# Graph network kernel: first stage with four input buffers, constants loaded in two groups, mask stores moved

**Trace summary.** The page is one execution under the profiler, slowest core; times in us unless marked ns, Lnnn a source line. Parts: engine busy times, 40 slices in busy tenths (PEclk is TensorE's granted clock), DMA queues, the critical chain, the costliest instruction groups (busy, mean ns, idle before and its releaser), DMA issues.

```text
span 3235.8 us, 64248 instructions
## 1 busy us (share of the span) xinstructions
PE 2428.2 (75%) x17807; PEld 1889.7 (58%) x17807; DVE 1981.0 (61%) x6068; ACT 820.1 (25%) x1911; POOL 1707.2 (53%) x1779
## 2 busy tenths in 40 slices
PE   7788888887456656566676665767667899999996
PEld 5444544544456555455555544555555588888875
DVE  3488888886655555567788776788888411111222
ACT  3467766775000000001111110111111311111110
POOL 0577666661677777677777757777777000000000
PEclk9899999997786787788888887888888799999998
DMA  6798877882333333334444433443433222332221
GB/s 205 228 274 254 241 238 232 240 235 67 90 110 110 110 109 110 91 108 126 120 127 127 126 100 96 123 121 119 121 109 110 76 98 100 102 101 93 87 93 62
DMA packets 186024, 435.93 MB, mean 135 GB/s; under 512 B 43251, under 2 KB 89705, under 8 KB 185961
## 3 DMA queue, kind: packets, MB, share of 16 engines
q0 software_dynamic: 93184, 272.74, 28.8%
q1 hardware_dynamic: 89178, 159.17, 15.3%
q10 hardware_dynamic: 3600, 3.28, 0.3%
HBM read 390.51 MB, written 44.51 MB: 134 GB/s over the span
## 4 chain that ended last, share of the span: by engine, by line
PE 35%; issue 20%; POOL 17%; DVE 13%; DMA 6%; ACT 4%; DVEq 4%; SPq 2%; POOLq 0%; ACTq 0%
PE banks L1462 18%; POOL gath L787 17%; DVE gath L2003 3%; PE banks L1305 3%; DMA gath<-h_table,idx_slot 3%; PE banks L1364 2%; PE banks L1352 2%; DVE onehot L1793 2%; PE banks L1209 2%; DVE gath L2000 2%; PE banks L1288 1%; PE banks L1239 1%; DVEq L1991 1%; ACT onehot L880 1%; PE banks L1126 1%
## 5 line engine op out<-in xcount | busy, mean ns | idle before, releaser
L787 POOL DMA_INDIRECT gath<-h_table,idx_slot x1248 | 1250.2, 1002 | 371.4 <-issue 344.6
L1305 PE MATMUL banks<-onehot,gath 128*128 128x128 f32 x4992 | 775.7, 324 | 349.4 <-DMA gath<-h_table,idx_slot 321.1
L1305 PEld LDWEIGHTS banks<-onehot,gath 128*128 128x128 f32 x4992 | 744.7, 236 | 396.8 <-DMA gath<-h_table,idx_slot 313.1
L1462 PE MATMUL banks<-gath,misc 128*128 128x256 bf16 x1875 | 515.9, 275 | 0.0
L1462 PE MATMUL banks<-acc,misc 128*128 128x256 bf16 x2500 | 420.3, 276 | 21.9 <-DMA misc<-counts 12.7
L1364 PE MATMUL banks<-gath 128*128 128x400 bf16 x832 | 216.6, 419 | 237.2 <-DVE gath L2003 237.0
L990 ACT ACTIVATE misc<-banks 128x400 f32 x208 | 93.4, 501 | 841.6 <-PE banks L1364 841.6
L2003 DVE TENSOR_SCALAR gath<-w_qkv 128x400 bf16<-128x400 f32 x832 | 292.2, 421 | 0.0
L1364 PEld LDWEIGHTS banks<-gath 128*128 128x128 bf16 x832 | 90.1, 116 | 342.7 <-DVE gath L2003 266.5
L1462 PEld LDWEIGHTS banks<-acc,misc 128*128 128x128 bf16 x2500 | 243.0, 98 | 68.6 <-issue 15.5
L785 POOL DMA_INDIRECT rh<-kv_table,idx_slot x208 | 215.5, 1036 | 100.1 <-issue 54.1
(11 more groups left out here) (225 smaller groups left out, 3237.4 us busy)
## 6 DMA issues: line engine op xcount, KB each, us to landing
misc<-counts SPq DMA_DIRECT2D x75, 800.0 KB, 4.3
counts<-misc SPq DMA_DIRECT2D x26, 800.0 KB
gath<-h_table,idx_slot POOLq DMA_INDIRECT x1248
rh<-in_dst_rows SPq DMA_DIRECT2D x106, 128.0 KB
w_qkv<-in_ef_t SPq DMA_DIRECT2D x106, 128.0 KB
q_win<-q_table SPq DMA_DIRECT2D x210, 64.0 KB
rh<-mask_dram SPq DMA_DIRECT2D x424, 8.0 KB
kv_table<-onehot SPq DMA_DIRECT2D x25, 256.0 KB, 2.2
```

What stands on the lines that cost most here:

```text
L787: pool.indirect_dma_start(row_slot[:, k, t, :], None, source, row_index).then_inc(gath_done[k][t // HALF], 16)
L1305: last = nc.tensor.matmul(banks[:, 3 * k + c, 0:P], row_slot[:, k, t, c * P:(c + 1) * P], onehot[:, k, t, :], start=(t == 0), stop=(t == T ...
L1462: last = nc.tensor.matmul(banks[:, slot, 0:D], c_slot[:, slot, c, :], parts[n % 2][j][:, c, :], start=(c == 0 and j == 0), stop=(c == NB - ...
```

**Starting point.**

| | us |
|---|---|
| median of 3 runs | 3248.29 (3246.89 to 3248.48) |
| span of the profiled execution | 3235.8 |
| PE busy in the span | 2428.2 (75%) |
| PE matmuls of the first stage (L1126), 300 records | 74.0 |
| PE idle before L1126, ended by the input blocks (prod<-in_x_t) | 24.4 |
| first matmul of the first stage starts | 6.52 |
| first matmul of the next stage starts | 112.26 |

**Task.**

```python
def _L0_gnn_ref(h, efeat, src, dst, Wq, Wk, Wv, W1, b1, W2, b2, Wo, bo):
    Q = (h @ Wq).reshape(n, H, HD)
    K = (h @ Wk).reshape(n, H, HD)
    V = (h @ Wv).reshape(n, H, HD)
    score = jnp.einsum('ehd,ehd->eh', Q[dst], K[src]) / np.sqrt(HD)
    score = score + jax.nn.relu(efeat @ W1 + b1) @ W2 + b2
    m = jax.ops.segment_max(score, dst, num_segments=n)
    ex = jnp.exp(score - m[dst])
    denom = jax.ops.segment_sum(ex, dst, num_segments=n)
    alpha = ex / denom[dst]
    out = jax.ops.segment_sum(alpha[:, :, None] * V[src], dst, num_segments=n)
    return out.reshape(n, D) @ Wo + bo
...
x = _layernorm(x + _L0_gnn_ref(x, edge_attr_64, src, dst, ...), axis=-1)
x = _layernorm(x + _L1_gnn_ref(x, edge_index, edge_weight, L1_gnn_W, L1_gnn_b), axis=-1)
x = _layernorm(x + _L2_gnn_ref(x, edge_weight1, L2_gnn_W, L2_gnn_b, src, dst), axis=-1)
x = _layernorm(x + _L3_gnn_ref(x, L3_gnn_W, L3_gnn_b, src, dst), axis=-1)
```

**Patch.** The input blocks get four buffers instead of two. The first ten constants are issued before the first store, eight more before the second, and ten after it; VectorE and GpSimd wait for the first thirteen only, and VectorE waits for the other fifteen before it signals the end of its preparation. TensorE's loop takes four blocks in an iteration instead of two, SyncE's too. Each row load (load_x) is issued four blocks later than its block, so that five are left for the end, behind the last wait. The mask stores move from after the stage to the last block but one, and their landing is awaited before GpSimd and the others are released. Semaphores of the path for unsorted edges, which does not run here, become names of others (one of these lines is shown).

```diff
@@ -50,6 +50,7 @@
 SC = NB * KW
 SET_BLOCKS = 5
 SETS = NB // SET_BLOCKS
+XT = 4
 
 
 PASS_NONE, PASS_VALUE, PASS_GCN1, PASS_GCN2, PASS_SAGE, PASS_SG1, PASS_SG2, PASS_SG3 = range(8)
@@ -171,7 +172,7 @@
         strip_no = w_qkv_t[:, 1300 + 2 * TG:1300 + 2 * TG + 2 * STRIPS]
         key_tile = w_qkv_t[:, 1300:1300 + 2 * TG].rearrange("p (k t) -> p k t", k=2)
         qkv_out = ohf[:, 0:6 * D].rearrange("p (k f) -> p k f", k=2)
-        xst = prod[:, :, :, :].rearrange("p a b d -> p (a b d)").rearrange("p (k c n) -> p k c n", k=4, c=FC)[:, 0:2, :, :]
+        xst = prod[:, :, :, :].rearrange("p a b d -> p (a b d)").rearrange("p (k c n) -> p k c n", k=XT, c=FC)
         oh_lo = prod[:, :, :, :].rearrange("p a b d -> p (a b d)").bitcast(BF16).rearrange("p (k t n) -> p k t n", k=2, t=TG)
         hf = h_rows[:, :, :].rearrange("p b d -> p (b d)")
         score = hf[:, 0:NT * HEADS]
@@ -270,7 +271,8 @@
 
 
         loaded = sem("loaded")
-        b2_loaded = sem("b2_loaded")
+        later_in = sem("later_in")
+        x_in = sem("x_in")
         gath_done = [[sem(f"gath_done{k}{half}") for half in range(2)] for k in range(2)]
         idx_ready = sem("idx_ready")
         pool_step = sem("pool_step")
@@ -279,7 +281,7 @@
         w_in = sem("w_in")
         setup_done = sem("setup_done")
         path_known = sem("path_known")
-        xt_in = [sem(f"xt_in{k}") for k in range(2)]
+        xt_in = [sem(f"xt_in{k}") for k in range(XT)]
         qkv_done = sem("qkv_done")
         qkv_act = sem("qkv_act")
         qkv_stored = [sem(f"qkv_stored{k}") for k in range(2)]
-        g_hid = sem("g_hid")
+        g_hid = hid_done
...
-        N_LOADS = 27
+        g_rel_ok = run_done
+        g_shift = seg_done
+        g_exp = shifted
+        g_msg = ex_ready
+        g_used = ex_back
+        g_closed = ex_copied
+        g_evac = weighted
+        g_zeroed = narrow_ready
+        g_deg = val_done
+        g_root = sums_copied
+        g_rows = win_done
+        g_turned = chunk_added
+        g_feat = oh_ready
+        g_prod = oh_strip
+        g_var = key_done
+        g_std = hi_done
+        g_link = mid_done
+
+        N_LOADS = 13
+        N_LATER = 15
 
         block = ctx.enter_context(nc.Block())
 
@@ -474,33 +477,33 @@
 
             def load_xt(b, k):
 
-                sp.wait_ge(qkv_done, b + 1)
+                wait(sp, qkv_done, b - XT + 3 if not isinstance(b, int) or b >= XT else 0)
                 sp.dma_start(xst[:, k, :, :], a["x_t"].rearrange("(c p) n -> p c n", p=P)[:, :, bass.ds(b * P, P)]
                              ).then_inc(xt_in[k], 16)
 
 
             for n, w in enumerate(("Wq", "Wk", "Wv")):
                 sp.dma_start(w_qkv[:, :, n * D:(n + 1) * D], w_view(a[w])).then_inc(w_in, 16)
-            load_xt(0, 0)
-            load_xt(1, 1)
+            for b in range(XT):
+                load_xt(b, b)
             loads = [
                 (src_i[:, 0:NT], a["src_t"]), (dst_i[:, :], a["dst_t"]),
                 (last_i, a["last"].partition_broadcast(P)), (first_i, a["first"].partition_broadcast(P)),
                 (run_i, a["dst_run"]), (prev_i, a["dst_prev"]), (far_i, a["dst_far"]),
                 (base_i[:, :], a["base"].partition_broadcast(P)), (half_i[:, :], a["half_base"].partition_broadcast(P)),
-                (chunk_i[:, :], a["chunk_base"].partition_broadcast(P)), (strip_first, a["strip_first"]), (b2c[:, :], a["b2_t"]),
-                (w1[0:FE, :], a["W1"]), (w1[FE:2 * FE, :], a["W1"]), (b1c[:, :], a["b1_t"]), (w2[:, :, :], w_view(a["W2"])),
+                (chunk_i[:, :], a["chunk_base"].partition_broadcast(P)), (strip_first, a["strip_first"]),
+                (w2[:, :, :], w_view(a["W2"])), (bias[:, 3, :], a["L3_b"].partition_broadcast(P)),
+            ]
+            later = [
+                (b2c[:, :], a["b2_t"]), (w1[0:FE, :], a["W1"]), (w1[FE:2 * FE, :], a["W1"]), (b1c[:, :], a["b1_t"]),
                 (ew, a["ew_t"]), (ew1[:, :], a["ew1_t"]),
                 (w_lin[:, 0, :, :], w_view(a["Wo"])), (w_lin[:, 1, :, :], w_view(a["L1_Wt"])),
                 (w_lin[:, 2, :, :], w_view(a["L2_Wt"][0:D, :])), (w_lin[:, 3, :, :], w_view(a["L2_Wt"][D:2 * D, :])),
                 (w_lin[:, 4, :, :], w_view(a["L3_W"])),
                 (bias[:, 0, :], a["bo"].partition_broadcast(P)), (bias[:, 1, :], a["L1_b"].partition_broadcast(P)),
-                (bias[:, 2, :], a["L2_b"].partition_broadcast(P)), (bias[:, 3, :], a["L3_b"].partition_broadcast(P)),
+                (bias[:, 2, :], a["L2_b"].partition_broadcast(P)), (b2b[:, :], a["b2"].partition_broadcast(P)),
             ]
-            assert len(loads) == N_LOADS
-            for dst, src in loads:
-                sp.dma_start(dst, src).then_inc(loaded, 16)
-            sp.dma_start(b2b[:, :], a["b2"].partition_broadcast(P)).then_inc(b2_loaded, 16)
+            assert len(loads) == N_LOADS and len(later) == N_LATER
 
 
 
@@ -510,33 +513,54 @@
                 sp.dma_start(kv_table[bass.ds(b * P, P), :], qkv_out[:, k, D:3 * D]).then_inc(qkv_stored[k], 16)
 
             def load_x(b):
-                sp.dma_start(x_rows[:, bass.ds(b, 1), :].rearrange("p a f -> p (a f)"), a["x"][bass.ds(b * P, P), :]).then_inc(b2_loaded, 16)
+                sp.dma_start(x_rows[:, bass.ds(b, 1), :].rearrange("p a f -> p (a f)"), a["x"][bass.ds(b * P, P), :]).then_inc(x_in, 16)
 
             def free_qkv(k, i):
                 sp.wait_ge(qkv_stored[k], i * 32 + 32)
                 sp.sem_inc(qkv_free, 1)
 
-            load_xt(2, 0)
-            store_qkv(0, 0)
-            with sp.Fori(0, NB // 2 - 1) as i:
-                load_xt(i * 2 + 3, 1)
-                store_qkv(i * 2 + 1, 1)
-                load_x(i * 2)
-                free_qkv(0, i)
-                load_xt(i * 2 + 4, 0)
-                store_qkv(i * 2 + 2, 0)
-                load_x(i * 2 + 1)
-                free_qkv(1, i)
-            for b in range(NB // 2 * 2 - 1, NB):
+            for n, (dst, src) in enumerate(loads + later):
+                sp.dma_start(dst, src).then_inc(loaded if n < N_LOADS else later_in, 16)
+                if n == 9:
+                    load_xt(XT, 0)
+                    store_qkv(0, 0)
+                elif n == 17:
+                    load_xt(XT + 1, 1)
+                    store_qkv(1, 1)
+                    free_qkv(0, 0)
+            load_xt(XT + 2, 2)
+            store_qkv(2, 0)
+            free_qkv(1, 0)
+            load_xt(XT + 3, 3)
+            store_qkv(3, 1)
+            free_qkv(0, 1)
+            with sp.Fori(1, (NB - XT) // XT) as i:
+                for k in range(XT):
+                    load_xt(i * XT + (k + XT), k)
+                    store_qkv(i * XT + k, k % 2)
+                    load_x(i * XT + (k - XT))
+                    free_qkv((k + 1) % 2, i * (XT // 2) + ((k + 1) // 2 - 1))
+            full = (NB - XT) // XT * XT
+            for b in range(full, NB):
+                if b + XT < NB:
+                    load_xt(b + XT, b % XT)
                 store_qkv(b, b % 2)
-                free_qkv((b - 1) % 2, (b - 1) // 2)
-            free_qkv((NB - 1) % 2, (NB - 1) // 2)
-            for b in range(NB - 3, NB):
+                if b < NB - 1:
+                    load_x(b - XT)
+                    free_qkv((b - 1) % 2, (b - 1) // 2)
+                if b == NB - 2:
+                    sp.wait_ge(mask_made, 2)
+                    sp.dma_start(mask_dram[0, 2 * P:2 * P + EP].rearrange("(p j) -> p j", p=P), mask_run).then_inc(mask_stored, 16)
+                    sp.dma_start(mask_dram[:, 0:2 * P], pad_row[:, 0:2 * P]).then_inc(mask_stored, 16)
+                    sp.dma_start(mask_dram[:, 2 * P + EP:(NT + 2 * TG + 4) * P], pad_row[:, 0:(2 * TG + 2) * P]).then_inc(mask_stored, 16)
+
+            sp.dma_start(q_table[NP:NA, :], qkv_out[:, (NB - 1) % 2, 0:D]).then_inc(qkv_stored[(NB - 1) % 2], 16)
+            free_qkv((NB - 2) % 2, (NB - 2) // 2)
+            sp.wait_ge(qkv_stored[(NB - 1) % 2], 32 * ((NB + 1) // 2) + 16)
+            sp.wait_ge(mask_stored, 48)
+            sp.sem_inc(qkv_free, 2)
+            for b in range(NB - 1 - XT, NB):
                 load_x(b)
-
-            sp.dma_start(q_table[NP:NA, :], qkv_out[:, (NB - 1) % 2, 0:D]).then_inc(qkv_stored[(NB - 1) % 2], 16)
-            sp.wait_ge(qkv_stored[(NB - 1) % 2], 32 * ((NB + 1) // 2) + 16)
-            sp.sem_inc(qkv_free, 1)
 
             def any_order_path():
 
@@ -608,13 +632,8 @@
                         sp.dma_start(dst_row[r * QW:(r + 1) * QW, k, :, :], a["dst_rows"][r:r + 1, bass.ds(g * 2, 2), :].partition_broadcast(QW)
                                      ).then_inc(dst_in[k], 16)
 
-                sp.wait_ge(mask_made, 2)
-                sp.dma_start(mask_dram[0, 2 * P:2 * P + EP].rearrange("(p j) -> p j", p=P), mask_run).then_inc(mask_stored, 16)
-                sp.dma_start(mask_dram[:, 0:2 * P], pad_row[:, 0:2 * P]).then_inc(mask_stored, 16)
```

(40 more changed lines are left out.)

**Effect.** About level: a run takes 0.25% less time than it did.

The changed kernel takes 3241.74 us (median of 20 runs) against 3248.45 us for the kernel before (20 runs beside them). The ratio is 0.9975 with a 95% interval of 0.9964 to 0.9986, which is 8.1 us (4.5 to 11.7) of 3248; the two medians differ by 6.7. Single runs of either kernel spread over about 20 us.

A forecast was written before the change was run, and what follows sets the result against it. The prediction took the first stage to be bound by its order of issue, not an engine. The last block 15.5 us earlier and a tail about 1 us shorter, the rest unchanged, gave about 16 us: 3232 us, range 3226 to 3240.

The forecast's parts named there:

- the mechanism: First stage: TensorE waits for input blocks requested only when a buffer falls free; four buffers let it run on from 14.3 us.
- the allowance of 6 us: First stage: added to 77.3 us for store waits, interleaved constants and fuller transfers; last block ends at about 83 us.
- the tail's 1 us: Last copy's end to next stage's first matmul, 12.8 us: loses mask stores, gains two row loads, about 1 us less.
- the nothing that was put down for the last passes: Everything behind the first stage and its tail: serial, keeps its length, so no gain or loss.
- blocks 2 and 3 under way before the constants: First stage's start: with four buffers TensorE runs on from 14.3 us, where it had stood 11.3 us.
- TensorE's own pace: First stage: 2.74 us a block against 3.18 before; 23 blocks at it would end at 77.3 us.

**Why the sign was right and the size wrong.**

The prediction was 3232 us, 16 us less, with a range of 3226 to 3240; measured were 3241.74, 0.25% and about 8 us less. The direction and the mechanism were right: the main cause of the gain is the four input buffers. They end TensorE's waits for input blocks (24.4 us idle before, 6.2 after, the first block's alone), so the stage's last copy starts at 85.7 us instead of 98.6. With two buffers and all else of the change kept, the last copy starts at 98.1 us, and the ratio to the kernel before is 1.0007 (0.9996 to 1.0018).

What failed is the allowance of 6 us for the first stage's remaining waits, which came out at 8.4 (last copy at 85.7 us against 77.3 for blocks without a wait), the sign of the tail's 1 us, and the nothing that was put down for the last passes. Step by step:

- The prediction had blocks 2 and 3 under way before the constants, so that TensorE runs on: right. Four blocks run without a gap, where before it stood 11.3 us after two. With all constants put ahead of the first store again, four buffers kept, the next stage starts only 2.3 us later (103.2 us).
- It allowed 6 us in the first stage for waits for stores, for constants between the stores and for fuller transfers. That was too little: the stage ended 12.9 us earlier instead of 15.5. The allowance named the right cause but not its weight. SyncE is one queue, and it issued eight constants between the first and the second store, which left at 19.5 us for a copy that had ended at 15.1, and ten more behind it. TensorE stood 2.0 and 2.1 us before blocks 4 and 5. Behind each pause its passes ran at the lower of its two clocks, 1.2 GHz (granted clock 0.75 in the mean of 20 to 30 us, passes of 0.63 us instead of 0.38): block 4 took 4.54 us where a block at 2.4 GHz takes 2.74. From 19.3 us, where block 3 ended, to the start of block 6 at 32.4 it took 13.1 us for two blocks that need 5.5 at 2.74 each: these 7.6 us alone are more than the whole allowance, and the slower clock, which the prediction didn't count, is 3.4 of them. With fifteen constants on GpSimd's queue instead, seven blocks ran through and the last copy started at 80.8 us.
- It took 2.74 us a block for TensorE's own pace, from two blocks in a row. This was a misreading. Without waits TensorE starts a block every 2.59 us (so from block 1 to block 3 of the kernel after, where it waits for nothing). The kernel's steady pace afterwards was 2.78, near enough to 2.74, but it was SyncE's: with the row loads taken off SyncE's queue it was 2.59. Counted from 2.59, 23 blocks would have ended 3.5 us before 77.3, so that what held the stage back was worth about 12 us in all.
- It had the tail, from the last copy to the next stage, 1 us shorter. This failed in sign. From the last copy's start to the next stage it took 15.1 us after and 13.6 before (14.5 to 15.1 in four traces against 13.6 and 13.7 in two). The prediction had counted issues and not what the transfers meet: GpSimd is now released before the next stage's first inputs are issued, its gathers and five row loads are in flight, and these inputs land in 6.0 us instead of 2.9. With the mask stores put back behind the stage the next stage started at 98.9 us, earlier by 2.0 us. With the first inputs issued right behind the last store it started at 93.8.
- It had everything behind keep its length. This was nearly right, and no worse can be shown. At the start of the pass behind the next stage the four traces of the change are at 815.3 to 818.6 us against 831.1 and 834.1 of the kernel before: the 12 us of the head are all there. In the last three passes the change has 692.1 to 692.8 us against 689.2 and 691.2, a loss of about 2.3 us whose cause is open; renamed semaphores, or 41 instructions put into SyncE's program, left them at 689.2 and 689.3. The passes between vary by over 20 us from one execution to the next, so a few us gained or lost there can't be seen.

The sum by measured terms: 12.9 us from the stage, 1.5 us lost in the tail, 2.3 us in the last passes, 9.1 us; the measured ratio of 0.9975 stands for 8.1 us (4.5 to 11.7), and three more measurements of the same kernel gave 0.9979, 0.9973 and 0.9966. The prediction's 16 us lie outside. The range failed on the three terms together, each off by 2.3 to 2.6 us. The terms are from single traces, and their agreement with the ratio is in part luck: taken from the start of the pass behind the next stage (a mean of 817.6 us in four traces of the change; 831.6 in four others, two of the kernel before and one each with only semaphores renamed or instructions added to SyncE's program) the gain would be 14 us there, and some 12 less the loss at the end. Whether the middle passes give back the rest stays open.

A warning on single traces: the profiled execution after is 10.4 us longer than that before, though the kernel is faster. The gathering passes in the middle took 1126 us in one trace of the kernel before and 1148 in another, as GpSimd's mean time to issue a gather was 1002 or 1012 ns. Landmarks of the first 850 us repeat within about 3 us in traces of one kernel; the span doesn't.

The lowest ratios go beyond the change: constants and row loads spread on GpSimd's queue, and the next stage's first inputs issued behind the last store, give 0.9932 (0.9909 to 0.9955), and with a part of VectorE's bias addition done before the stage's end 0.9928 (0.9904 to 0.9952). The fifteen constants alone on GpSimd's queue already give 0.9945 (0.9925 to 0.9966), which these intervals don't tell from either.

**What to carry to other kernels.**

When one queue issues constants, stores, loads and the signals that free buffers, count its issues per block (here four of 0.33 to 0.5 us each plus waits, 2.78 us a block) and put what nothing waits for soon on another queue, but not all at once: fifteen constants moved were worth 4.9 us at the stage's end, while five large row loads in a burst on top of them let two copies come 8.1 and 6.6 us behind the one before instead of 2.8 and took the 4.9 us back. At a stage's end, issue what the next stage needs first before anything that releases a competitor: that was worth 7 us at the start of the next stage (93.8 us instead of 100.8). And follow a gain of some us by landmarks in the trace and by repeated runs, as the span of one execution here varies by more than the gain.

**What the runs showed of the hardware.**

- GpSimd stands while VectorE adds two SBUF operands. With constants and row loads spread on GpSimd's queue, a copy of 128x16 took 5.73 us instead of 0.20 behind VectorE's addition of 6.83 us, and in the kernel after, the issue of a gather did so too (timeline, VectorE and GpSimd):

```profile
95.24 6.83 DVE L2032 TENSOR_TENSOR x_rows<-x_rows,bias 128x6400 f32<-128x6400 f32 x1 [7.23 <-DMA x_rows<-in_x]
96.13 6.75 POOL L804 DMA_INDIRECT gath<-kv_table,idx_slot  x1 [0.30 <-issue]
```

  The issue ends 0.8 us behind the addition (102.07 and 102.88); its neighbours took 0.95 us in all. It is so wherever the two met: in nine traces the issue took 6.6 to 7.6 us and ended 0.8 us behind the addition, and in eight others it was GpSimd's copy, which ended within 0.1 us of it. With most of the addition done earlier, the copy took 0.20 us. The Trainium skill's page "SBUF — State Buffer", section "SBUF: two separate sides", says that a VectorE instruction with two SBUF inputs and a GpSimd instruction that reads SBUF lock each other out for a whole instruction; the copy agrees. Its section "Who interferes with whom" infers that such an addition leaves the making of descriptors alone; the 6.75 us differ, and the measurement decides. This issue also reads its indices (idx_slot), so the first rule may cover it; no run here separates the two.
- The issue time of the same 1248 gathers averaged 993 to 1011 ns in four executions of the kernel after, 1002 and 1012 ns in two of the kernel before, and 987 to 1014 ns in all traces. Between 993 and 1011 ns lie 22 us over the 1248, and the stretch that holds them took 1125.9 and 1148.0 us.
- Transfers reached 330 GB/s at a DMA share of 0.99 over 16 us. With loads issued from GpSimd's queue beside SyncE's, at 253 to 272 GB/s and a share of 0.82 to 0.84, the stage's stores of kv_table took 4.0 us to land, against 2.2 in the kernel after (239 GB/s, a share of 0.74). Whether the fuller transfers or the second queue did it isn't separated.
